# Second group's keys split in the prologue, its projection chunks from step 0 on, and the later probability transposes in the score banks

## The edit

The context columns of group 1 (batches 4 to 7) are loaded in one piece in the prologue, into the buffer that held group 0's, and split there on ScalarE and GpSimd; before, they came as slices in step 0. The loads of the first slices of later batches wait for that. VectorE takes the first layer norm's statistics ahead of the low half of `wo`. Group 0 now has two chunks in each of its four steps. The transposes of the probability quarters 2 and 3 go to `psA` banks 1 and 2, once the scores there have been read, so `psB` serves the chunks and the quarters 0 and 1. In steps without chunks VectorE copies quarters 2 and 3 between the two halves of the row maxima. TensorE transposes quarter 3 right behind quarter 2.

```diff
@@ chunks_of
-            if g == 0:
-                return ((), (0, 1), (2, 3, 4), (5, 6, 7))[b]
             return (2 * b, 2 * b + 1)
@@ banks
         place = {use: k for k, use in enumerate(order)}
+        in_B = [use for use in order if use[0] == "kq" or use[2] < 2]
+        place_B = {use: k for k, use in enumerate(in_B)}
         def bank(*use):
-            return Bk[place[use] % 2]
+            if use in place_B:
+                return Bk[place_B[use] % 2]
+            return A[:, use[2] - 1, :]
@@ ctx_steps
-            if n == 0:
-                return (GB, GB + 1), (GB + 2, GB + 3, 2 * GB)
-            return ((2 * GB + n,) if 2 * GB + n < B else ()), ()
+            return (2 * GB + n,) if 2 * GB + n < B else ()
@@ SP: load_slice
-                if m < GB + 2:
-                    sp.wait_ge(ctx_lo, GB)
+                if m < (GB if kind == "x" else 2 * GB) + 2:
+                    sp.wait_ge(ctx_lo, 2 * GB)
@@ SP: prologue
-            for m in (GB, GB + 1):
-                load_slice(m, "c")
-                load_slice(m, "x")
+            sp.wait_ge(ctx_lo, GB)
+            sp.dma_start(craw[:, :, :], t.ctxT.rearrange("(k p) n -> p k n", p=P)[:, :, GT:2 * GT]).then_inc(craw_in, 16)
             sp.wait_ge(wq_lo, 1)
             for m in range(GB):
                 load_x(m)
+            for m in (0, 1):
+                load_slice(2 * GB + m, "c")
+                load_slice(GB + m, "x")
             load_x(GB)
@@ POOL: prologue
             for m in range(GB):
                 x_lo0(m)
+            for m in range(GB, 2 * GB):
+                ctx_low(m)
             rstd1(0)
@@ ACT: prologue
             kq_copy(0, 4)
             kq_copy(0, 5)
+            for m in range(GB, 2 * GB):
+                ctx_high(m)
             for i in (0, 1):
                 w_split("o", i)
@@ ACT: step
                 if has(n - 3):
                     x2T_high(n - 3)
-                for m in late:
-                    ctx_high(m)
                 if has(n):
                     exponentials(n, 2)
@@ DVE: prologue
-            for m in "vo":
-                for i in (0, 1):
-                    w_low(m, i)
+            for i in (0, 1):
+                w_low("v", i)
             for m in range(GB):
                 ln1(m)
+            for i in (0, 1):
+                w_low("o", i)
@@ DVE: step
                     peaks(n, 0)
+                if has(n - 1) and not chunks_of(n):
+                    p_copy(n - 1, 2)
+                    p_copy(n - 1, 3)
+                if has(n):
                     peaks(n, 1)
...
-                if has(n - 1):
+                if has(n - 1) and chunks_of(n):
                     p_copy(n - 1, 2)
                     p_copy(n - 1, 3)
@@ PE: bank_free
-                k = place[use] - 2
-                if k >= 0:
-                    kind, m, i = order[k]
+                if use not in place_B:
+                    pe.wait_ge(masked, 2 * min(use[1] + 2, B))
+                elif place_B[use] >= 2:
+                    kind, m, i = in_B[place_B[use] - 2]
@@ PE: kq
-                if g and i in (0, 1, 2, 3) and (i == 0 or g == 1):
+                if g and i == 0:
                     pe.wait_ge(ctx_lo, GB * (g + 1))
@@ PE: step
                 if has(n - 1):
                     p_turn(n - 1, 2)
+                    p_turn(n - 1, 3)
                 if has(n - 3):
                     x2_turn(n - 3)
                 if has(n - 1):
-                    p_turn(n - 1, 3)
                     attend(n - 1, (0, 1))
```

More of the change, by code:

```diff
@@ L240, in raw @@
         def raw(m, kind):
-            i = m % 2 + (2 if kind == "x" else 0)
+            i = m % GB if kind == "c" and m < 2 * GB else m % 2 + (2 if kind == "x" else 0)
             return craw[:, :, i * SQ:(i + 1) * SQ]
@@ L245, in raw_sem, with raw_count @@
             return slice_in[m % 2 + (2 if kind == "x" else 0)]
-        def raw_count(m):
-            return 16 * ((m - GB) // 2 + 1)
+        def raw_count(m, kind):
+            return 16 * ((m - (GB if kind == "x" else 2 * GB)) // 2 + 1)
         def tokens(m):
@@ L311, in step @@
                     load_x(n + GB + 1)
-                for m in ctx_steps(n)[0] + ctx_steps(n)[1]:
+                for m in ctx_steps(n):
                     if m + 2 < B:
@@ L405, in _ @@
                 x_lo0(m)
+            for m in range(GB, 2 * GB):
+                ctx_low(m)
             rstd1(0)
             def step(n):
-                early, late = ctx_steps(n)
                 if has(n - 2):
@@ L413, in step @@
                     normalise(n - 1, 1)
-                for m in early:
+                for m in ctx_steps(n):
                     ctx_low(m)
@@ L417, in step @@
                     x_low(m)
-                for m in late:
-                    ctx_low(m)
                 if has(n - 2):
@@ L449, in ctx_high @@
             def ctx_high(m):
-                act.wait_ge(raw_sem(m, "c"), raw_count(m))
+                if m < 2 * GB:
+                    act.wait_ge(craw_in, 32)
+                else:
+                    act.wait_ge(raw_sem(m, "c"), raw_count(m, "c"))
                 ge(act, V_full, m - 2 * GB + 1)
@@ L455, in x_high @@
             def x_high(m):
-                act.wait_ge(raw_sem(m, "x"), raw_count(m))
+                act.wait_ge(raw_sem(m, "x"), raw_count(m, "x"))
                 act.wait_ge(B_full, full("kq", m // GB - 1, 2 * KC - 1))
@@ L601, in _ @@
             dve.wait_ge(consts_in, 32)
+            dve.wait_ge(w_lo["o"], 2)
             def halves(m, h):
```

## The program it belongs to

```python
def block(x, ctx):
    n = layernorm(x)
    q, k, v = heads(n @ WQ.T), heads(ctx @ WK.T), heads(ctx @ WV.T)
    attn = softmax(where(tril, q @ k.T / sqrt(32), -inf))
    x = x + merge(attn @ v) @ Wfc.T + bfc
    n = layernorm(x)
    probs = softmax(n @ gate_w.T)                   # 16 experts
    w, idx = top_k(probs per expert, 12)            # 12 rows of each batch
    routed = scatter_add(idx, w * ffn_expert(n[idx]))
    return x + routed + ffn_shared(n)               # ffn: (gelu(n@Wg.T) * (n@Wu.T)) @ Wd.T
```

## The kernel as it stood

| what | us |
|---|---|
| profiled execution, its own time | 1814.99 |
| its span in the trace | 1813.3 |
| PE busy in the span | 1740.5 (96%) |
| PE busy in 40 to 55 us, granted clock 0.72 | 3.35 of 15.00 |
| PE busy in 55 to 75 us, granted clock 0.87 | 18.50 of 20.00 |
| PE busy in 155 to 225 us, granted clock 1.00 | 68.67 of 70.00 |
| PE busy in 435 to 505 us, granted clock 0.94 | 62.62 of 70.00 |
| PE busy in 505 to 575 us, granted clock 0.84 | 55.28 of 70.00 |

### One profiled run, no edit

How to read it: one execution, slowest core, us unless ns; L and a number is a source line. 1 busy time by engine, 2 the same in 40 slices (tenths; PEclk the granted TensorE clock), 3 DMA queues, 4 the chain that set the end, 5 groups by cost and what they waited for, 6 DMA issues and landing times.

```text
span 1813.3 us, 29448 instructions
## 1 busy us (share of the span) xinstructions
PE 1740.5 (96%) x10916; PEld 1541.0 (85%) x10916; DVE 858.6 (47%) x1399; ACT 788.2 (43%) x2059; POOL 451.9 (25%) x516
## 2 busy tenths in 40 slices
PE   7799999999878999999999999999999999999996
PEld 6677777777647899999999999999999999999995
DVE  4566666666654341122235554454545545554531
ACT  4566666666543211111124444444444444444431
POOL 2454455454430031000011111122222211121111
PEclk9899999999989999999999999999999999999998
DMA  6233342333226223112335554555555545555521
GB/s 192 74 83 110 114 128 83 114 105 115 90 97 212 76 54 71 33 56 70 139 104 168 157 148 141 160 155 152 156 150 156 156 144 147 155 154 153 150 41 18
DMA packets 121082, 216.78 MB, mean 120 GB/s; under 512 B 39764, under 2 KB 59320, under 8 KB 120988
## 3 DMA queue, kind: packets, MB, share of 16 engines
q1 hardware_dynamic: 105212, 177.11, 31.4%
q0 software_dynamic: 15776, 38.40, 9.5%
HBM read 170.06 MB, written 45.40 MB: 119 GB/s over the span
## 4 chain that ended last, share of the span: by engine, by line
PE 68%; DVE 1%; ACT 1%; POOL 0%; issue 0%; ACTq 0%
PE psG L80 8%; PE psG L82 8%; PE psG L81 8%; PE psU L82 7%; PE psU L81 7%; PE psU L80 7%; PE psY L80 7%; PE psY L81 7%; PE psY L82 7%; PE psY L1143 1%; DVE h_lo L87 0%; DVE hg L1307 0%; POOL out L1080 0%; ACT h_hi L1181 0%; ACT hg L1205 0%
## 5 line engine op out<-in xcount | busy, mean ns | idle before, releaser
L1205 ACT ACTIVATE hg<-psG 128x384 f32<-128x384 f32 (+1 forms) x192 | 95.3, 496 | 614.8 <-PE psU L82 614.8
L1307 DVE TENSOR_TENSOR hg<-psU,hg 128x384 f32<-128x384 f32 (+1 forms) x192 | 108.1, 563 | 469.5 <-ACT hg L1205 469.5
L493 ACT ACTIVATE probs<-probs,peak 100x100 f32<-100x100 f32 x512 | 186.3, 368 | 108.3 <-DVE peak L629 108.3
L80 PE MATMUL psY<-dn_hi,h_hi 128*128 128x512 f32 x584 | 229.6, 393 | 2.1 <-DVE h_lo L87 2.1
L82 PE MATMUL psY<-dn_hi,h_lo 128*128 128x512 f32 x584 | 230.7, 395 | 0.0
L81 PE MATMUL psY<-dn_lo,h_hi 128*128 128x512 f32 x584 | 230.1, 394 | 0.0
L87 DVE TENSOR_TENSOR gu_lo<-gu_raw,gu_hi 128x1024 fp32r<-128x1024 f32 x135 | 165.6, 1227 | 45.0 <-ACT gu_hi L1181 45.0
L1066 POOL DMA_INDIRECT xg<-after_attention_normed,idx_gather x48 | 48.8, 1017 | 550.3 <-PE psY L1143 535.9
L87 DVE TENSOR_TENSOR h_lo<-hg,h_hi 128x384 fp32r<-128x384 f32 (+1 forms) x192 | 108.3, 564 | 122.0 <-ACT h_hi L1181 122.0
L1181 ACT ACTIVATE h_hi<-hg 128x384 fp32r<-128x384 f32 (+1 forms) x192 | 101.7, 529 | 128.3 <-DVE hg L1307 128.3
L1181 ACT ACTIVATE gu_hi<-gu_raw 128x1024 fp32r<-128x1024 f32 x135 | 141.3, 1047 | 0.3 <-DMA gu_raw<-in_wgu 0.3
(11 more groups left out here) (169 smaller groups left out, 3914.1 us busy)
## 6 DMA issues: line engine op xcount, KB each, us to landing
gu_raw<-in_wgu SPq DMA_DIRECT2D x135, 512.0 KB, 4.3
dn_raw<-in_wdn SPq DMA_DIRECT2D x136, 256.0 KB, 3.3
xin<-in_x SPq DMA_DIRECT2D x32, 200.0 KB
xres<-in_x SPq DMA_DIRECT2D x32, 200.0 KB
after_attention<-x SPq DMA_DIRECT2D x32, 200.0 KB
after_attention_normed<-xn SPq DMA_DIRECT2D x32, 200.0 KB
normed_turned_hi<-x2T_hi SPq DMA_DIRECT2D x8, 800.0 KB, 4.1
normed_turned_lo<-x2T_lo SPq DMA_DIRECT2D x8, 800.0 KB, 5.8
```

What stands on the lines that cost most here:

```text
L80: nc.tensor.matmul(out, lhs.hi[li], rhs.hi[ri], start=first, stop=False)
L493: last = nc.scalar.activation(scores, scores, ACT.Exp, bias=peak[:, m % 2, h:h + 1], scale=DK ** -0.5, accum_out=total[:, m % 2, h:h + 1])
L1205: nc.scalar.activation(hg[:, f % 2, 0:n], G[f % 2][:, 0:n], ACT.Gelu).then_inc(gelu_done, 1)
L1307: nc.vector.tensor_tensor(hg[:, f % 2, 0:n], U[f % 2][:, 0:n], hg[:, f % 2, 0:n], ALU.mult)\
```

## A guess before measuring

The prediction took TensorE to bound the attention almost everywhere, so its semaphore waits count. It summed 7 + 7.5 + 5 = 19.5 us, less about 1 for waits that move, to 1795 us, range 1789 to 1802.

## Measured

The kernel now needs 1.6% less time.

The kernel after takes 1783.45 us (median, 1782.26 to 1784.5) against 1813.54 us: 0.9835 of before, 95% interval 0.9822 to 0.9848.

What follows compares the result with a forecast made beforehand.

Steps and rivals of the forecast that it cites:

- The side: Whole kernel: faster by over 0.2%, chance 0.95; within 0.2% 0.03, slower 0.02.
- the three places: Where TensorE stands at semaphores: the start 7 us, steps with chunks 7.5, last steps without chunks 5.
- waits that move: Whole kernel: about 1 us taken off the 19.5 us sum for waits that reappear elsewhere.
- the size of the waits in the steps with chunks: Steps with chunks: waits from sharing two banks, 5.2 and 2.6 us, both go; 7.5 us counted.
- The start: Before the first probability transposes: two chunks fill the 11.58 us hole, 4.4 us; softmax ends some 3 sooner; about 7.
- The fear that the query slices come late: Start: first query slices load behind the second group's splits, ScalarE may wait; so 3.64 us and splits not fully counted.
- The last steps: Last steps without chunks: 5 of 8.1 us waiting for VectorE's copies go; softmax latency becomes the next wait.
- The strongest way to the other side: Third transposes wait for the second mask, 1 us in each of 31 steps: +12 us, 1826 us; no separate chance.

## Review

### Why the prediction missed, and where it was right

**The side was right, and the three places were.** The time fell by 30 us, 1813.54 to 1783.45. Of it the starts of the scores in the two traces put 10.6 us into the steps up to batch 4, 13.8 into the 24 steps with chunks behind it, 7.6 into three full steps without chunks, and -1.5 behind them. The forecast was 7, 7.5 and 5 us, with 1 us off for waits that move.

**The main cause is the pair of banks that chunks and probability transposes had shared.** With quarters 2 and 3 of the probabilities in the score banks, their copies earlier in the steps without chunks, quarter 3 transposed right behind quarter 2, and the old prologue, the kernel took 1794.12 us against 1813.9, 19.8 us less. By the traces the banks themselves gave some 12.5 us of this in the 24 steps with chunks and 2.8 at the start, the order of the transposes 1.3, and by the times of two kernels the earlier copies 4.3; the figures come from different executions, so their sum is near 19.8 and not equal to it. With the second group's keys split in the prologue and two chunks in each of group 0's steps, but the old banks, it took 1807.0, 6.9 us less.

**The step that failed most: the size of the waits in the steps with chunks.** The prediction took the waits that the profile lists, 5.2 us of transposes for a chunk's copy and 2.6 of chunks for a quarter's copy, as all that the shared banks cost, and counted 7.5. The steps gave 13.8. In these traces TensorE's matmuls overlap: where none waits, the next one starts 0.07 to 0.17 us before the end that the profile gives the one before it. An idle time is counted from that end, so each wait costs the printed time plus the lost overlap, and a wait that is hardly longer than the overlap is not printed. Step 13 of before lost 0.59 us where 0.44 is printed and 0.25 where 0.19 is. Six steps of 14.20 us lost 0.21 in two waits too short to be printed: quarter 3 started 0.41 us behind the normed rows' transposes instead of 0.34, and the chunk 0.60 us behind the application instead of 0.48. The six steps with the router turn lost 0.21 as well, but not to the banks. With quarter 3 transposed behind the normed rows again, still in its score bank, these kept their old 16.88 us, while the other three of each four stayed at 14.00 to 14.02. So the rival, that the new order of the transposes saves the time, holds for these six steps and for no other of the 24. That kernel took 1788.15 us, 3.9 more than the kernel after, and the order in these steps explains 1.3 of it; the rest stays open. The sum is 12 x 0.90 + 6 x 0.21 for the banks and 6 x 0.21 for the order, 13.3 of the 13.8 us; the other 0.5 stood in two odd steps of before, 15.05 and 14.56 us long.

The Trainium skill says in "TensorE: Matmul & The Clock Gate", section "Step-by-step: what each phase is for", that the drain of one matmul overlaps the fill of the next, and that only an isolated matmul pays for its drain. The trace agrees: 512-column matmuls of 0.39 us start 0.23 us apart. The page "Perfetto Trace Analysis" of the Trainium skill, at its head, calls matmul busy time a bad metric of how close a kernel is to roofline, because matmuls are pipelined. Here the stretch from 155 to 225 us was 98% busy before, and each step of 14.9 us in it still gave back 0.90 us.

**The start: the sum was too small, and its terms were the wrong way round.** TensorE stood 11.58 us before the first probability transposes. The prediction gave the two chunks that fill this hole 4.4 us and the earlier softmax 3, 7 together; the start gave 10.6. Measured from the first scores to those of batch 4, the banks gave 2.8 us, which the prediction had at nothing there, the earlier split 6.3 and the fill 2.1 (1.8 to 3.8 over four executions); the first scores themselves came 0.6 us later. The split was undervalued because only ScalarE's part of it was looked at. The timeline of GpSimd, kernel before:

```profile
52.68 1.03 POOL L87 TENSOR_TENSOR cT_lo<-craw,cT_hi 128x400 fp32r<-128x400 f32 x1 [2.58 <-ACT cT_hi L433]
53.66 1.52 POOL L388 TENSOR_TENSOR probs<-probs,total 100x800 f32<-100x800 f32 x1
```

and kernel after:

```profile
47.90 1.52 POOL L390 TENSOR_TENSOR probs<-probs,total 100x800 f32<-100x800 f32 x1 [2.47 <-DVE total L639]
```

VectorE had the reciprocal of the first half's sums at 47.6 us in both kernels, the first line before and the second after:

```profile
47.61 0.20 DVE L634 RECIPROCAL total<-total 100x8 f32<-100x8 f32 x1 [1.15 <-ACT probs L493]
47.62 0.20 DVE L639 RECIPROCAL total<-total 100x8 f32<-100x8 f32 x1 [1.35 <-ACT probs L499]
```

Before, GpSimd stood in front of its normalisation with a slice to split, for whose high half ScalarE waited 3.64 us on a DMA; the half was multiplied 5.8 us later. With the split in the prologue and the chunks left as they were, TensorE's hole fell to 5.39 us. The fear that the query slices come late, for which the prediction held the term down, cost little: ScalarE waited 1.68 us for one, and began the exponentials at 44.21 us, against 44.58 before and some 0.6 us after VectorE had the first maxima (43.64). The fill is worth less than two chunks because the step behind it grew: from the first transposes to the next scores it took 14.20 us, against 12.18 without the fill. Its first chunk stood 1.22 us for a copy, and the chunk took 4.17 us instead of 3.28; the granted clock from 47 to 64 us was 0.80 against 0.85.

**The last steps: the waits went, a new one came, and the size was near.** TensorE waited 8.1 us there for VectorE's copies of quarters 2 and 3. The forecast was 5 us of it, with the softmax's latency as the next wait. The three full steps fell from 13.63 to 11.09 us. That is 7.6 us, though the printed waits there fell by only 3.3 (three times 2.42, against 4.0 for the residual). The rest is clock: over step 30 the granted clock was 0.87 before and 1.00 in the kernel after. After a wait of 2.42 us the matmuls ran for a while at the lower rate: the second half of the application took 0.89 us from start to start instead of 0.48, and the twelve matmuls of the values 4.24. After 1.35 us the twelve took 3.18. The lines of before:

```profile
490.08 0.95 PE L822 MATMUL psA<-pT,v 100*32 100x100 f32 x16 [2.42 <-DVE pT L638]
490.97 0.75 PE L80 MATMUL psD<-wv_hi,cT_hi 128*100 128x512 f32 x1
491.51 0.63 PE L81 MATMUL psD<-wv_lo,cT_hi 128*100 128x512 f32 x1
```

The next wait was the residual, not the softmax, except in the step of batch 31. There VectorE stood 3.09 us for the quarters that TensorE transposes behind the router, with the second half of the maxima behind them; the wait for the probabilities grew from 2.1 to 5.4 us. With the copies late again in all steps, and the score banks in use, the kernel took 1788.57 us against 1784.24, and these steps 13.72 us. So the score banks alone do not free these steps; the place of the copies does, and it is worth 4.3 us after what it gives back.

**The strongest way to the other side did not come.** It was that the third transposes wait 1 us in each of 31 steps for the next batch's scores to be masked, which would have given 1826 us. This wait appears in no trace as a wait of TensorE, as its 2.5 us of slack in step 13 had said.

### What to carry to other kernels

Price a short wait on TensorE from start to start of its matmuls, against a step that has no wait, and not by the printed idle time; count the waits as well as their microseconds. When an engine seems to be late, read what stands in front of the late work in its own queue: here GpSimd had its operand for nearly 6 us. Where two uses share a pair of banks, a third place that is free in that part of the step can be worth more than the printed waits add up to, here about 12.5 us where 7.8 are printed. Judge it in every kind of step: in the steps with the router turn the new bank gave nothing and the new order 0.21 us.

### What the runs showed of the hardware

The same program paid differently for the same wait. In step 30 of the kernel after TensorE waits 1.35 us for the residual in both profiled executions. In the first the values' matmuls then ran at full rate:

```profile
473.64 0.47 PE L80 MATMUL psD<-wv_hi,cT_hi 128*100 128x512 f32 x1 [1.35 <-DVE x L655]
473.95 0.40 PE L81 MATMUL psD<-wv_lo,cT_hi 128*100 128x512 f32 x1
```

In the second they ran at the lower of the two rates, 1.2 GHz instead of 2.4, and the twelve took 4.51 us instead of 3.18:

```profile
473.51 0.58 PE L80 MATMUL psD<-wv_hi,cT_hi 128*100 128x512 f32 x1 [1.35 <-DVE x L655]
473.89 0.63 PE L81 MATMUL psD<-wv_lo,cT_hi 128*100 128x512 f32 x1
```

The granted clock from 440 to 520 us was 0.90 and 0.87. After 2.42 us of standing the lower rate came in all three steps, before and with the copies late. So a tail with such waits scattered by more than a microsecond between two executions, and differences of this size between two single traces are not to be explained by the code.
